# First attention of an eight-core transformer kernel: the sparse mask of three key tiles moves from TensorE to GpSimd

## The chip, the cores and the metric

One Trainium2 chip, all 8 cores, no traffic between them. Every core computes the first layer's attention for all four batches and from then on mostly its own part of the output. The metric is the device time of the slowest core in microseconds. Engines are named TensorE (PE; its weight loads PEld), VectorE (DVE), ScalarE (ACT), GpSimd (POOL) and SyncE (SP).

## The reference

Four layers run one after the other. Only the attention of the first one matters here: sixteen heads of size 16, 512 tokens, four batches. Each query may look at the 64 keys before or at its position that have the highest key score; early queries, with fewer than 64 keys behind them, have their own position repeated.

```python
def _L0_attn_ref(x, Wq, bq, Wk, bk, Wv, bv, Wo, bo, Wks, bks):
    q = (x @ Wq.T + bq).reshape(B, T, nh, hs).transpose(0, 2, 1, 3)
    ...                                             # k and v alike
    key_scores = x @ Wks + bks
    causal = pos[None, :] <= pos[:, None]
    masked = jnp.where(causal[None], key_scores[:, None, :], -jnp.inf)
    _, top_k_idx = jax.lax.top_k(masked, 64)
    top_k_idx = jnp.minimum(top_k_idx, pos[None, :, None])
    ...
    logits = jnp.einsum('bhtd,bhtkd->bhtk', q, sparse_k) * scale
    probs = jax.nn.softmax(logits, axis=-1)
    out = jnp.einsum('bhtk,bhtkd->bhtd', probs, sparse_v)
    return out.transpose(0, 2, 1, 3).reshape(B, T, C) @ Wo.T + bo
```

## The kernel before

`attention` is one function that runs three times in the kernel; here it is the first use, with `mask="sparse"`, B = 4, `LEAD=8`, `SHIFT_AT=1`. Its work is cut into 16 steps, n = 4b + g, of one batch b and one group g of four heads (`GH`). In each step there are four tiles kt of 128 keys. TensorE makes scores twice. `rows` (L783) makes them with queries on the partitions, for the maximum of each query; it runs eight tiles (`LEAD`) ahead, so two steps. VectorE adds the mask and takes the maximum in one instruction per head (`maxima`, L1118). `columns` (L800) makes them with keys on the partitions, for tile kt only for the queries from kt*128 on (512, 384, 256 and 128 columns), with the shift by the maximum built in by extra rows of the operands. TensorE then adds the transposed mask, which holds 0 or -1e30, by a matmul with the identity (L803), and in tile 0 a small constant for repeated positions (`c.fold`, L806; its counterpart in the rows is L789). ScalarE takes the exp into `pt` (L1459): one instruction a head in tiles 0 and 1, one for two heads in tile 2, one for four in tile 3, so 11 a step. `values` (L821) multiplies by the values and accumulates all four tiles in bank 7.

The order is written out by hand on each engine. TensorE's loop goes over tiles and in them over heads: `columns`, then `rows_ahead`, and after the third head's columns the `values` of the tile before, so products come one tile late and the last of a step in tile 0 of the next. After the tile comes `between_tiles`: value projections of the next batch in steps g = 0, the counting and the transposes of its mask in g = 1, query and key projections in g = 2 and 3, and the output of the batch before. VectorE follows the same order with its own `between_tiles`: with g = 0 it runs `comparison` for each tile (L1045, L1049, L1053 to L1057), which compares the key scores with each other, with g = 1 `mask_tile` (L1063). PSUM banks 0 to 3 go round among rows, 4 to 6 among columns; TensorE waits for the reader of the bank it takes. ScalarE copies bank 7 out (`sums_out`, L1391) after tile 0's exps of the next step. `spread_rows` (L1139) is VectorE's copy of the shifts into the queries.

The mask: `counts` makes for each query tile q the number of higher keys by matmuls of a 0/1 comparison with ones and a triangle (L718), plus 1024 for future keys by a matmul of `c.future` (L720), all 512 columns wide; `mask_tile` turns it into 0 or -1e30; `mask_transposes` (L728) turns it round and ScalarE's `mask_copy` (L1376) puts it as bf16 into `maskt`.

GpSimd has little to do in this attention: `spread` copies the values of the next step (L1505) and `add_bias` adds the output bias to the residual (L1523, two instructions in each step with g = 3). In the last layer's attention it also zeroes future keys by a select (L1514), one tile before their product.

Of the kernel before, what the change touches and what calls it, by code (L numbers as in the profile page):

```python
# [149 lines left out]
class ConstantMaker:  # L150
# [7 lines left out]
    def gpsimd(self, pool):  # L158
# [343 lines left out]
def attention(k, c, name, h, src, pre, w, out_mode, mask, x=None, ctx_out=None, more=None, load_here=False, then=None,  # L502
# [11 lines left out]
    tri = sparse or causal  # L514
    row, col = attention_slots(sparse, tri, B, LEAD, SHIFT_AT)
# [15 lines left out]
            ("qs", NG * GH * T, BF16), ("ks_", NG * GH * T, BF16), ("pt", 2 * GH * T, F32), ("selb", GH, BF16),  # L531
# [8 lines left out]
    if sparse:  # L540
        bufs += [("maskb", 2 * TPB * T, BF16), ("maskt", 2 * TPB * T, BF16), ("ksr", T, F32), ("kcol", TPB, F32),
                 ("junk", P, F32), ("eq", P, F32), ("gb", TPB * T, BF16)]
    with stage(k, name, sems, bufs) as s:
# [5 lines left out]
        pt = [s["pt"][:, i * G:(i + 1) * G] for i in range(2)]  # L549
# [12 lines left out]
        if sparse:  # L562
            maskb = [s["maskb"][:, i * TPB * T:(i + 1) * TPB * T] for i in range(2)]
            maskt = [s["maskt"][:, i * TPB * T:(i + 1) * TPB * T] for i in range(2)]
# [92 lines left out]
        def _(pe):  # L657
# [54 lines left out]
            def counts(b, q):  # L712
# [62 lines left out]
            def rows(x, t, j):  # L775
# [12 lines left out]
                if fold:  # L788
                    mm = nc.tensor.matmul(s.ps[:, bank, o:o + P], c.fold[:, :], c.lnm[:, 0:P], start=False, stop=True)  # L789
# [3 lines left out]
            def columns(x, kt, j):  # L793
# [7 lines left out]
                                      qs[x.g][:, j * T + q0:(j + 1) * T], start=True, stop=not sparse)  # L801
# [3200 lines left out]
```

## Time and profile before

| what | value |
|---|---|
| time of three runs | median 991.91 us (991.62 to 993.72) |
| profiled execution, span of the slowest core | 1032.7 us (cores: 1011.3 to 1032.7); the page lists no other time of this execution |
| busy share of the span | PE 89%, PEld 48%, DVE 66%, ACT 41%, POOL 7% |
| first attention | 75.7 to 404 us of the span; its step loop 140 to 400 us |

The page gives one profiled execution. Busy time counts a matmul from its start to a modelled end, and matmuls overlap: what one costs is the distance from its start to the next one's start. "Idle before" an instruction is the time its engine stood still in front of it, with the instruction that released it.

### The profile page before, as it was taken

Reading aid. Unit: us, or ns where it says so; the run is one execution under the profiler, and the core shown is the slowest. Engines: PE = TensorE matmul, PEld = TensorE weight load, DVE = VectorE, ACT = ScalarE, POOL = GpSimd, SP = SyncE. Lnnn points to the kernel's source line nnn. Section 1 sums busy time; section 2 is a strip of 40 time slices with the busy share of each in tenths; the row PEclk is TensorE's granted clock in tenths of the full one; section 3 lists DMA queues with packets and bytes.
Section 4 is the critical chain, followed back from the end, with each engine's and each line's share of the span. In section 5 each row is a group of like instructions: output and inputs, shape, how many; then the busy total and the mean of one; then the engine's idle time right before and its main releaser. Section 6 shows DMA issues by size and latency. Waiting matters only on the chain. (4 is left out here: it accounts for less than half of the span.)

```text
span 1032.7 us, 12923 instructions; the slowest of 8 cores (1011.3 to 1032.7 us)
## 1 busy us (share of the span) xinstructions
PE 914.4 (89%) x4469; PEld 495.7 (48%) x4469; DVE 678.0 (66%) x1711; ACT 423.9 (41%) x727; POOL 74.3 (7%) x149
## 2 busy tenths in 40 slices
PE   5997899999989999999917979979988999997786
PEld 4884354455445454444404422344465566443465
DVE  1785878687697965785987579276442677473373
ACT  0132535535535553235784427610223321555234
POOL 1101000101001010000000102010000000022100
PEclk9998888888899999888866889999998888888898
DMA  8831623222232300000000373030000000460000
GB/s 224 248 114 39 168 43 63 63 68 55 63 71 52 77 2 1 1 31 16 0 0 21 84 188 117 1 123 0 1 1 1 26 15 1 110 176 1 2 1 11
DMA packets 38053, 58.83 MB, mean 57 GB/s; under 512 B 5333, under 2 KB 27619, under 8 KB 37604
## 3 DMA queue, kind: packets, MB, share of 16 engines
q1 hardware_dynamic: 37988, 58.00, 21.9%
q8 instruction: 36, 0.59, 0.2%
q14 instruction: 29, 0.24, 0.1%
HBM read 45.93 MB, written 12.06 MB: 56 GB/s over the span
## 5 line engine op out<-in xcount | busy, mean ns | idle before, releaser
L1459 ACT ACTIVATE a_pt<-a_ps 128x512 f32<-128x512 f32 (+1 forms) x284 | 152.2, 572 | 159.2 <-PE a_ps L803 88.0
L783 PE MATMUL a_ps<-a_ks_,a_qs 96*128 96x512 bf16 (+3 forms) x384 | 129.3, 339 | 8.5 <-DMA a_ks_<-a_scratch 5.9
L1118 DVE CUSTOM_DVE_ANT_0 a_ps<-a_ps,a_maskb 128x128 f32<-128x128 f32 (+3 forms) x256 | 119.6, 518 | 25.1 <-PE a_ps L789 16.4
L800 PE MATMUL a_ps<-a_qs,a_ks_ 128*128 128x512 bf16 (+3 forms) x384 | 123.5, 332 | 5.3 <-DVE a_qs L1139 3.1
L821 PE MATMUL a_ps<-a_pt,a_vsb 128*32 128x512 f32 (+3 forms) x768 | 82.3, 502 | 10.5 <-POOL a_pt L1514 8.6
L141 PE MATMUL a_ps<-identb 128*128 128x512 bf16 x291 | 84.9, 407 | 2.2 <-PEq L99 2.2
L1123 DVE TENSOR_REDUCE a_nmf<-a_ps 128x1 f32<-128x512 f32 (+3 forms) x108 | 66.8, 666 | 26.4 <-PE a_ps L786 15.1
L800 PEld LDWEIGHTS a_ps<-a_qs,a_ks_ 128*128 128x128 bf16 x384 | 38.3, 101 | 88.2 <-ACT a_pt L1459 36.9
L803 PE MATMUL a_ps<-a_maskt,identb 128*128 128x512 bf16 (+3 forms) x256 | 80.6, 317 | 0.0
L690 PE MATMUL a_ps<-a_xfb,a_wqk 128*128 128x512 f32 x96 | 51.6, 688 | 8.0 <-DVE a_wks L1215 6.5
L783 PEld LDWEIGHTS a_ps<-a_ks_,a_qs 96*128 96x128 bf16 x384 | 39.9, 104 | 38.3 <-issue 11.4
L2017 PE MATMUL f0u_ps<-f0u_xfb,a_rows 128*128 128x512 f32 x96 | 50.1, 687 | 0.7 <-ACT f0u_xfb L1952 0.7
L2017 PE MATMUL f0u_ps<-f0u_xfb,f_up 128*128 128x512 f32 x96 | 50.6, 699 | 0.0
L2418 PE MATMUL m_r_ps<-m_wq,m_r_xfb 128*128 128x512 f32 x96 | 43.4, 613 | 4.2 <-DVE m_r_prod L2763 4.2
L141 PEld LDWEIGHTS a_ps<-identb 128*128 128x128 bf16 x291 | 29.5, 103 | 34.8 <-issue 17.1
L297 PE MATMUL tok_ps<-tok_wall,tok_x0b 128*128 128x256 f32 x128 | 30.5, 402 | 12.3 <-DVE tok_wall L277 12.3
L1146 DVE RECIPROCAL a_rden<-a_ps 128x16 f32<-128x16 f32 x24 | 6.1, 255 | 50.6 <-PE a_ps L840 50.6
L1014 DVE SCALAR_TENSOR_TENSOR a_rb<-a_ps,a_bqk,a_hib 128x512 f32<-128x512 f32 x24 | 18.0, 751 | 28.0 <-ACT a_hib L1366 20.2
L1118 DVE DVE_READ_ACCUMULATOR2_ANT a_nmf<- 128x1 f32 x256 | 35.5, 139 | 0.3
L2017 PEld LDWEIGHTS f0u_ps<-f0u_xfb,f_up 128*128 128x128 f32 x96 | 21.4, 223 | 29.0 <-issue 27.2
L690 PEld LDWEIGHTS a_ps<-a_xfb,a_wqk 128*128 128x128 f32 x96 | 19.9, 217 | 30.4 <-issue 30.0
L1505 POOL COPY a_vsb<-a_v 128x256 f32<-128x256 f32 x24 | 9.7, 406 | 339.1 <-PE a_ps L821 294.2
(508 smaller groups left out, 1643.8 us busy)
## 6 DMA issues: line engine op xcount, KB each, us to landing
a_qs<-a_scratch SPq DMA_DIRECT2D x24, 192.0 KB, 3.9
a_ks_<-a_scratch SPq DMA_DIRECT2D x24, 192.0 KB, 4.5
tok_x1b<-in_xT SPq DMA_DIRECT2D x2, 2048.0 KB, 12.5
a_scratch<-a_hib SPq DMA_DIRECT2D x24, 128.0 KB
a_scratch<-a_midb SPq DMA_DIRECT2D x24, 128.0 KB
a_scratch<-a_lob SPq DMA_DIRECT2D x24, 128.0 KB
a_qs<-a_scratch SPq DMA_DIRECT2D x24, 128.0 KB, 4.7
a_ks_<-a_scratch SPq DMA_DIRECT2D x24, 128.0 KB, 4.8
```

Source lines behind the costliest of these rows:

```text
L141: k.nc.tensor.matmul(s.ps[:, bank, :], c.identb[:, :], c.identb[:, None, :].to_broadcast([P, TPB, P]), start=True, stop=True)
L297: mm = nc.tensor.matmul(s.ps[:, t % 4, 0:C], xs[b % 2][:, a * T + j * P:a * T + (j + 1) * P], s["wall"][:, a * C:(a + 1) * C], start=a == ...
L690: mm = nc.tensor.matmul(s.ps[:, bank, :], w.wqk[:, i * 2 * C + QK_ORDER[m] * P:i * 2 * C + (QK_ORDER[m] + 1) * P], xf[:, i * T:(i + 1) * T ...
L783: mm = nc.tensor.matmul(s.ps[:, bank, o:o + W], qs[x.g][0:R, j * T + t * P:j * T + (t + 1) * P], ks[x.g][0:R, j * T:j * T + W], start=True ...
L800: mm = nc.tensor.matmul(s.ps[:, bank, o:o + W], ks[x.g][:, j * T + kt * P:j * T + (kt + 1) * P], qs[x.g][:, j * T + q0:(j + 1) * T], start ...
L803: mm = nc.tensor.matmul(s.ps[:, bank, o:o + W], c.identb[:, :], maskt[x.bp][:, kt * T + q0:(kt + 1) * T], start=False, stop=kt > 0)
L821: mm = nc.tensor.matmul(s.ps[32 * j:32 * j + 32, 7, q0:T], vs[x.par][:, (kt * GH + j) * 32:(kt * GH + j + 1) * 32], pt[kt % 2][:, j * T + ...
L1118: one = nc.vector.tensor_tensor_reduce(scores, scores, m, 1.0, -3e38, ALU.add, ALU.max, nm[x.par][:, first + jj:first + jj + 1])
L1123: nc.vector.tensor_reduce(nm[x.par][:, first:first + n_], scores, AX.X, ALU.max).then_inc(s["mx"], 1)
L1459: nc.scalar.activation(to, copy_rows(s.ps[:, bank, 0:heads * (T - q0)], T - q0), ACT.Exp).then_inc(s["ex"], 1)
L2017: mm = nc.tensor.matmul(s.ps[:, 2 + n % 6, :], wt[:, i * FF + m * P:i * FF + (m + 1) * P], xf[b][:, i * T:(i + 1) * T], start=i == 0, stop ...
L2418: mm = nc.tensor.matmul(s.ps[:, 4 + 2 * (n % 2) + u, :], xf[b % 2][:, i * T + j * P:i * T + (j + 1) * P], wq[:, i * 3 * EH + q * EH + u * ...
```

## The change

In the first attention only (the other two have `LAG` 1, and for them all is as before):

- `columns`: only tile 0 still gets the mask by a matmul, from `maska`. For tiles 1 to 3 ScalarE's `mask_copy` writes relu(1 + mask), which is 1 or 0, as int32 into `maskt`, and after the exp GpSimd multiplies the float's bits, read as an integer, by it (`hide_unchosen`): 4 instructions of 384 columns, 2 of 2x256, 1 of 4x128 each step.
- `values` waits for that multiply and comes two tiles late instead of one (`LAG = 2`); `pt` has three buffers instead of two. The sums of a step are copied out after tile 1's exps of the next.
- `rows`: the constant of repeated positions is no longer added.
- `counts` and `mask_tile` work on the columns up to the query tile's end; the 1024 is added on the diagonal block alone, so `c.future` shrinks from 2048 to 128 columns and one select.

```diff
-        for t in range(TPB):
-            cols = slice(t * T, (t + 1) * T)
-
-            nc.gpsimd.affine_select(out=c.future[:, cols], in_=c.future[:, cols], compare_op=ALU.is_ge,
-                                    fill=1024.0, base=t * P, pattern=[[-1, T]], channel_multiplier=1)
+        nc.gpsimd.affine_select(out=c.future[:, :], in_=c.future[:, :], compare_op=ALU.is_ge,
+                                fill=1024.0, base=0, pattern=[[-1, P]], channel_multiplier=1)
...
+    LAG = 2 if sparse else 1
+    KEPT = sum(T - i * P for i in range(1, TPB))
...
+        def kept(bp, kt, q0):
+            end = sum(T - i * P for i in range(1, kt + 1))
+            return maskt[bp][:, end - (T - q0):end]
+
+        def weights_of(n, kt):
+            return pt[(TPB * n + kt) % (LAG + 1)]
+
+        def hidden(n, kt):
+            parts = sum(GH // per_bank(i) for i in range(1, TPB))
+            return parts * n + sum(GH // per_bank(i) for i in range(1, kt + 1))
...
+                W = (q + 1) * P
                 for j in range(q + 1):
-                    nc.tensor.matmul(s.ps[:, bank, :], c.tri[:, :] if j == q else c.onesb[:, :],
-                                     s["gb"][:, j * T:(j + 1) * T], start=j == 0, stop=False)
-                nc.tensor.matmul(s.ps[:, bank, :], c.identb[:, :], c.future[:, q * T:(q + 1) * T],
+                    nc.tensor.matmul(s.ps[:, bank, 0:W], c.tri[:, :] if j == q else c.onesb[:, :],
+                                     s["gb"][:, j * T:j * T + W], start=j == 0, stop=False)
+                nc.tensor.matmul(s.ps[:, bank, q * P:W], c.identb[:, :], c.future[:, :],
                                  start=False, stop=True).then_inc(s["sc"], 1)
...
-                if fold:
-                    mm = nc.tensor.matmul(s.ps[:, bank, o:o + P], c.fold[:, :], c.lnm[:, 0:P], start=False, stop=True)
...
-                                      qs[x.g][:, j * T + q0:(j + 1) * T], start=True, stop=not sparse)
-                if sparse:
-                    mm = nc.tensor.matmul(s.ps[:, bank, o:o + W], c.identb[:, :],
-                                          maskt[x.bp][:, kt * T + q0:(kt + 1) * T], start=False, stop=kt > 0)
-                    if kt == 0:
-                        mm = nc.tensor.matmul(s.ps[:, bank, 0:P], c.fold[:, :], c.lnm[:, 0:P], start=False, stop=True)
+                                      qs[x.g][:, j * T + q0:(j + 1) * T], start=True, stop=not sparse or kt > 0)
+                if sparse and kt == 0:
+                    nc.tensor.matmul(s.ps[:, bank, :], c.identb[:, :], maska[x.bp], start=False, stop=False)
+                    mm = nc.tensor.matmul(s.ps[:, bank, 0:P], c.fold[:, :], c.lnm[:, 0:P], start=False, stop=True)
...
+                if sparse and kt:
+                    pe.wait_ge(s["msk"], hidden(x.n, kt))
...
-                            if kt:
-                                values(x_, kt - 1)
+                            if kt >= LAG:
+                                values(x_, kt - LAG)
                             elif before is not None:
-                                values(before, TPB - 1)
+                                values(before, TPB + kt - LAG)
...
-                one = nc.vector.tensor_scalar(maskb[b % 2][:, q * T:(q + 1) * T], s.ps[:, bank, :], 63.5, NEG, ALU.is_ge,
+                W = (q + 1) * P
+                one = nc.vector.tensor_scalar(maskb[b % 2][:, q * T:q * T + W], s.ps[:, bank, 0:W], 63.5, NEG, ALU.is_ge,
...
+                if kt == 0:
+                    nc.scalar.copy(maska[b % 2], s.ps[:, bank, :]).then_inc(s["ex"], 1)
+                    return
+                if b >= 2 and kt == 1:
+                    act.wait_ge(s["msk"], hidden(NG * (b - 1) - 1, TPB - 1))
+                nc.scalar.activation(kept(b % 2, kt, kt * P), s.ps[:, bank, kt * P:T], ACT.Relu,
+                                     bias=c.ones[:, 0:1]).then_inc(s["ex"], 1)
...
-                    if 4 * n + kt >= 2:
-                        act.wait_ge(s["ov"], 4 * n + kt - 1)
+                    if TPB * n + kt > LAG:
+                        act.wait_ge(s["ov"], TPB * n + kt - LAG)
...
-                    if kt == 0 and before is not None:
+                    if kt == LAG - 1 and before is not None:
                         sums_out(before)
...
+            def hide_unchosen(x, kt):
+
+                heads = per_bank(kt)
+                q0 = kt * P
+                for part in range(GH // heads):
+                    pool.wait_ge(s["ex"], exp_slot(x.n, kt, part * heads) + 1)
+                    block = copy_rows(weights_of(x.n, kt), T).bitcast(I32)[:, part * heads:(part + 1) * heads, q0:T]
+                    keep = kept(x.bp, kt, q0)[:, None, :].to_broadcast([P, heads, T - q0])
+                    nc.gpsimd.tensor_tensor(block, block, keep, ALU.mult).then_inc(s["msk"], 1)
...
+                    if sparse and kt:
+                        hide_unchosen(x_, kt)
                     if kt < 2 and x_.g == 3:
                         add_bias(x_.b, kt)
```

## Rows read from the trace of the kernel before

**Rows 1.** The page, busy tenths in 40 slices of the span

```profile
PE   5997899999989999999917979979988999997786
...
PEclk9998888888899999888866889999998888888898
```

**Rows 2.** Waits of TensorE, 140 to 400 us: total, times, longest (us)

```profile
PE a_ps L783 <- DVE a_nmf L1118: 2.1, 3, 1.0
```

**Rows 3.** Busy time by step, core 7 (steps 0, 4, 8, 11, 12, sum)

```profile
core 7: us, PE busy (x) PEld busy (x) DVE busy (x) ACT busy (x) POOL busy (x), PEclk, DMA share, GB/s
140.10:160.50 20.40, 20.35 (x131) 11.09 (x132) 15.09 (x59) 8.97 (x16) 0.45 (x1) 0.81 0.14 28
...
217.10:234.70 17.60, 17.50 (x114) 9.48 (x113) 15.30 (x60) 7.22 (x15) 0.45 (x1) 0.81 0.32 69
...
295.75:311.80 16.05, 14.95 (x114) 8.30 (x113) 14.84 (x58) 7.04 (x15) 0.40 (x1) 1.00 0.35 66
...
342.95:355.70 12.75, 11.55 (x98) 5.69 (x96) 12.49 (x47) 6.91 (x15) 0.40 (x1) 1.00 0.40 73
355.70:366.80 11.10, 11.10 (x98) 5.73 (x96) 10.21 (x46) 6.80 (x14) 0.40 (x1) 1.00 0.23 60
...
sum 260.00, PE 253.62 PEld 131.41 DVE 196.94 ACT 129.36 POOL 15.99; mean PE 15.85 PEld 8.21 DVE 12.31 ACT 8.08 POOL 1.00
```

**Rows 4.** Timeline of TensorE at full clock: start, duration (us), engine, line, tiles

```profile
321.94 0.22 PE L803 MATMUL a_ps<-a_maskt,identb 128*128 128x128 bf16 x1
321.99 0.38 PE L783 MATMUL a_ps<-a_ks_,a_qs 96*128 96x512 bf16 x1
...
329.42 0.32 PE L803 MATMUL a_ps<-a_maskt,identb 128*128 128x384 bf16 x1
329.58 0.27 PE L783 MATMUL a_ps<-a_ks_,a_qs 96*128 96x256 bf16 x1
```

**Rows 5.** Groups of GpSimd by shape, whole span: busy us, mean ns, idle before

```profile
L1514 POOL TENSOR_SCALAR_AFFINE_SELECT a_pt<-a_pt 128x256 f32<-128x256 f32 x32 | 12.9, 411 | 48.4 <-ACT a_pt L1459 48.4
L1523 POOL TENSOR_TENSOR h<-h,a_rows 128x512 f32<-128x512 f32 x8 | 10.4, 1322 | 6.8 <-PE a_ps L803 6.8
...
L2216 POOL TENSOR_TENSOR h<-h,a_beta 128x512 f32<-128x512 f32 x2 | 2.9, 1482 | 7.0 <-issue 7.0
...
L3690 POOL TENSOR_TENSOR h<-h,i_x 128x256 f32<-128x256 f32 x2 | 1.4, 714 | 6.9 <-issue 6.9
```

**Rows 6.** Timeline of GpSimd in the step loop

```profile
184.46 2.94 POOL L1523 TENSOR_TENSOR h<-h,a_rows 128x512 f32<-128x512 f32 x2 [6.78 <-PE a_ps L803]
...
254.07 2.50 POOL L1523 TENSOR_TENSOR h<-h,a_rows 128x512 f32<-128x512 f32 x2
```

**Rows 7.** Timeline in step 0: first exps of tile 1, product of tile 2

```profile
145.77 1.54 ACT L1459 ACTIVATE a_pt<-a_ps 128x384 f32<-128x384 f32 x3 [2.10 <-PE a_ps L803]
...
155.30 0.74 PE L821 MATMUL a_ps<-a_pt,a_vsb 128*32 128x256 f32 x8
```

**Rows 8.** Groups of VectorE by shape, 140 to 400 us

```profile
L1139 DVE COPY a_qs<-a_mrow 32x2048 bf16<-32x2048 bf16 x16 | 11.6, 722 | 0.5
...
L1049 DVE SCALAR_TENSOR_TENSOR a_eq<-a_ksr,a_kcol,before 128x128 f32<-128x128 f32 x12 | 4.2, 353 | 0.4
```

**Rows 9.** Timeline of VectorE, alone and beside GpSimd's adds

```profile
63.02 0.96 DVE L1568 SCALAR_TENSOR_TENSOR early_nat<-early_p,early_t 128x768 f32<-128x768 f32 x1
...
185.08 1.19 DVE L1139 COPY a_qs<-a_mrow 32x2048 bf16<-32x2048 bf16 x1
...
254.69 0.33 DVE L1118 CUSTOM_DVE_ANT_0 a_ps<-a_ps,a_maskb 128x128 f32<-128x128 f32 x1
...
255.43 1.95 DVE L1568 SCALAR_TENSOR_TENSOR early_nat<-early_p,early_t 128x768 f32<-128x768 f32 x1
```

**Rows 10.** Timeline of ScalarE and TensorE in the last step

```profile
391.22 0.58 ACT L1391 COPY a_osb<-a_ps 128x512 f32<-128x512 f32 x1
391.69 1.28 ACT L1459 ACTIVATE a_pt<-a_ps 128x384 f32<-128x384 f32 x3
...
399.63 0.43 PE L821 MATMUL a_ps<-a_pt,a_vsb 128*32 128x128 f32 x8 [0.75 <-ACT a_pt L1459]
```

More of the change, by code:

```diff
@@ L27 @@
 U32 = mybir.dt.uint32
+I32 = mybir.dt.int32
 I16 = mybir.dt.int16
@@ L540, in attention @@
     if sparse:
[L541 removed]
+        bufs += [("maskb", 2 * TPB * T, BF16), ("maskt", 2 * KEPT, I32), ("maska", 2 * T, BF16), ("ksr", T, F32), ("kcol", TPB, F32),
                  ("junk", P, F32), ("eq", P, F32), ("gb", TPB * T, BF16)]
@@ L548, in attention @@
         ks = [s["ks_"][:, i * G:(i + 1) * G] for i in range(NG)]
-        pt = [s["pt"][:, i * G:(i + 1) * G] for i in range(2)]
+        pt = [s["pt"][:, i * G:(i + 1) * G] for i in range(LAG + 1)]
         nm = [s["nmf"][:, i * TPB * GH:(i + 1) * TPB * GH] for i in range(2)]
@@ L563, in attention @@
             maskb = [s["maskb"][:, i * TPB * T:(i + 1) * TPB * T] for i in range(2)]
-            maskt = [s["maskt"][:, i * TPB * T:(i + 1) * TPB * T] for i in range(2)]
+            maskt = [s["maskt"][:, i * KEPT:(i + 1) * KEPT] for i in range(2)]
+            maska = [s["maska"][:, i * T:(i + 1) * T] for i in range(2)]
         def normed(b):
@@ L781, in rows @@
                 o = j % per_slot * W
-                fold = sparse and t == 0
                 mm = nc.tensor.matmul(s.ps[:, bank, o:o + W], qs[x.g][0:R, j * T + t * P:j * T + (t + 1) * P],
-                                      ks[x.g][0:R, j * T:j * T + W], start=True, stop=not causal and not fold)
+                                      ks[x.g][0:R, j * T:j * T + W], start=True, stop=not causal)
                 if causal:
@@ L822, in values @@
                                           vs[x.par][:, (kt * GH + j) * 32:(kt * GH + j + 1) * 32],
-                                          pt[kt % 2][:, j * T + q0:(j + 1) * T], start=kt == 0, stop=kt == TPB - 1)
+                                          weights_of(x.n, kt)[:, j * T + q0:(j + 1) * T], start=kt == 0, stop=kt == TPB - 1)
                 mm.then_inc(s["ov"], 1)
@@ L939, in _ @@
             end = Step(CORE_STEPS - 1)
-            values(end, TPB - 1)
+            for kt in range(TPB - LAG, TPB):
+                values(end, kt)
             left = col_bank(col["att", B - 1, 1] + 1)
@@ L1375, in mask_copy @@
                 bank = wait_slot(col["mask", b, kt])
-                nc.scalar.copy(maskt[b % 2][:, kt * T + kt * P:(kt + 1) * T], s.ps[:, bank, kt * P:T]
-                               ).then_inc(s["ex"], 1)
+                if kt == 0:
[5 more added lines that the diff above has]
+                                     bias=c.ones[:, 0:1]).then_inc(s["ex"], 1)
             def att_copy(b, i):
@@ L1457, in _ @@
                         bank = wait_slot(col["exp", n, kt, part])
-                        to = copy_rows(pt[kt % 2], T)[:, part * heads:(part + 1) * heads, q0:T]
+                        to = copy_rows(weights_of(n, kt), T)[:, part * heads:(part + 1) * heads, q0:T]
                         nc.scalar.activation(to, copy_rows(s.ps[:, bank, 0:heads * (T - q0)], T - q0), ACT.Exp
@@ L3910, in build @@
                 c.before, c.future = (ctx.enter_context(nc.sbuf_tensor(n, [P, cols], BF16))
-                                      for n, cols in (("before", P), ("future", TPB * T)))
+                                      for n, cols in (("before", P), ("future", P)))
                 w = attention_weights(k, ctx, "a0", sparse=True)
```

4 lines of the change are left out of this document (2 added, 2 removed).

## The prediction

> **What bounds the kernel now.** I read the profile from coarse to fine. The slices of the page [rows 1] place the granted clock; the waits of TensorE [rows 2] say whether it ever stands still in the first attention (140 to 400 us of the span); the table of busy time by step [rows 3] says how close VectorE is behind it. There are 16 steps (batch b, head group g, n = 4b + g), and I cut them where ScalarE copies the finished sums, which begins each step's second tile.
>
> TensorE waits for nothing worth counting: its longest named wait inside the 260 us sums to 2.1 us [rows 2], and it is busy 253.6 of 260 us [rows 3]. VectorE is busy 196.9. So TensorE sets the pace and a removed matmul is worth its whole pitch, until VectorE is next. By step that margin differs: step 0 has TensorE 20.35 against VectorE 15.09, step 4 17.50 against 15.30, step 8 14.95 against 14.84 in 16.05 us, step 11 11.55 against 12.49 in 12.75, step 12 11.10 against 10.21 [rows 3]. Steps with g = 0 carry the key comparisons on VectorE. Steps 8 and 11 already belong to VectorE. The granted clock is 0.81 of 2.4 GHz in steps 0 and 4 and 1.00 in step 8 [rows 3]; it rises in step 7.
>
> Durations are from the slowest core's execution, 1032.7 us of span, 4.1% above the 991.91 us median. All cores run the first attention alike up to 400 us there, so I take the sum over unchanged.
>
> **What TensorE loses.** Pitch from start to start at full clock: a 384-column mask matmul is 0.16 us (329.42 to 329.58), a 128-column one 0.05 (321.94 to 321.99) [rows 4]; that is 0.42 us per 1000 columns, so 256 columns are 0.11. Per step go 12 mask matmuls (4 x 384, 4 x 256, 4 x 128 = 3072 columns) and the 4 folds of 128 in the row scores (512): 3584 columns, 1.50 us at 1.00, 1.85 at 0.81. Counting falls from 7168 columns a batch to 4352: 1.2 us, 1.45 at 0.81, three times inside the loop. Steps 1 to 7 give 7 x 1.85 = 13, step 0 1.85, steps 8 to 14 7 x 1.5 = 10.5, counting 4.1: 29.5 us. Step 15 I treat as the tail below. The counting of batch 0, the narrower mask tiles on VectorE and the constants lie before the loop; the constants' shorter GpSimd work is covered by the token mixer's matmuls. I count 0 there, at most 2 us gained.
>
> **Where VectorE takes over.** Not gained: step 4 0.3 us (TensorE would need 15.7, VectorE 15.3 and gaps), step 8 1.0 (floor 14.84 plus about 0.7 of gaps), step 11 1.4 (nothing can be gained), step 12 0.8. That is 3.5; 26 us are left.
>
> **What GpSimd gains to do.** Per step 7 integer multiplies, 4 of 384 columns and 3 of 512 (2 x 256 and 4 x 128). No row has an integer multiply. The nearest is the two-input float add: 1.32 us for 512 columns, 1.25 each back to back (2.50 for two), 0.71 for 256 [rows 5, 6], so 2.1 ns a column and 0.98 us for 384. Ends from rows: the one-input select, 0.41 us for 256 columns, so about 0.8 for 512, below; the slowest two-input add, 1.48, above [rows 5]. I take the add: same two streams in, one out. A step costs 4 x 0.98 + 3 x 1.25 = 7.7 us, with the copy 8.1, with the bias adds of g = 3 10.6, against steps of 11 to 20 us. GpSimd is not the bound at that price; its latency is covered by the second tile of lag: in the shortest steps (10 us, tiles of 2.4) the product of tile 1 comes up two tiles and three heads on, 5.8 us after tile 1 starts, and GpSimd is done with it after some 4.7.
>
> **First call.** The first two-input add of this stage started 6.78 us after GpSimd's previous instruction ended, although what it needed was long there; later ones follow at once [rows 6], and another stage's add has 7.0 us of "issue" before it [rows 5]. I read it as code loading. It now falls into step 0: the first 384-column exp ends at 146.3, the multiplies start at 153.1 and tile 1 is masked at 157.0, while TensorE is at that place of the next-but-one tile at 155.3, less 1.2 saved by then [rows 7]. Stall 3, and about 1 more at the next product: minus 3.9. The Trainium skill (GPSIMD Engine Reference, Instruction dispatch) puts the first call after loading at about 6 us; the trace agrees with 6.78.
>
> **The shared port.** VectorE's copy into the queries takes 0.72 us on average but took 1.19 when it started inside a GpSimd add; a VectorE instruction with two inputs in SBUF that takes 0.96 alone took 1.95, ending when the add had ended plus its own time. The masked maximum, one input in PSUM, ran inside the same add at its usual 0.33 [rows 8, 9]. So VectorE instructions with two SBUF inputs (and that copy) wait for the running GpSimd instruction to end. That is what speaks against this change. The comparisons are of this kind: three of their instructions per tile, 12 a step with g = 0, 36 in the loop, some 0.35 us each [rows 8]. GpSimd is busy from the second tile's first exp for 7.7 us, which meets about 2.5 of a step's 4 comparisons. Each then waits some 0.5 + 0.8 + 0.4 = 1.7 us (what is left of a 1.0 to 1.25 us multiply each time). That is 4.3 us in each of steps 4 and 8, where VectorE has no slack left; in step 0 it lies in the stall above. The query copy and the splits cost about 0.5 in each of steps 7, 11 and 12. Together minus 10. The ends are 0 and every one of the 24 in steps 4 and 8 waiting a full 1.25: 30.
>
> The same rule stands in the Trainium skill (SBUF — State Buffer, the single rule on the shared port pair): an exclusive lock, held for a whole instruction. Without it the sum would be that of the rival "free port" below.
>
> **Tail and ScalarE.** In step 15 the exps of tile 1 start at 391.69, the last product at 399.63 [rows 10]. Now GpSimd has from 392.1: 3.9, a bias add 1.25, 2.5, 1.25, so 401.0: minus 1.5, and the 1.5 of that step is not gained. The sums' copy moves behind tile 1's exps; TensorE reaches the next accumulation in bank 7 some 1.1 us after its last columns of tile 1 (about 2500 columns of other work), ScalarE needs an exp 0.5 and a copy 0.58 [rows 10] and may be an exp behind. Steps without extra work there (g = 0, last batch) may lose 0.3 each: minus 1.5. The mask copies become activations with bias of the same size on an engine busy 129 of 260 us: 0 (ScalarE has 7 us free a step should its table be reloaded). ScalarE's other waits are for products that are as late as before in tile order.
>
> **Sum.** 26 - 3.9 - 10 - 1.5 - 1.5 = 9.1 us, with the batch-0 part some 10: 991.9 - 10 = **982 us**.
>
> **Rivals.**
> 1. Free port (0.15). The waits of VectorE overlap its waits for TensorE anyway, or GpSimd yields. For: the comparisons have 1 to 2 us of slack in steps 0 and 4. Against: the 1.95 us row. Time: 982 - 10 = 972.
> 2. GpSimd becomes the bound (0.27; slower end). The integer multiply is not the float add: a 32-bit product can need more than one pass. At 1.5 times the price a step is 11.5 + 0.4 us (14.4 for g = 3): steps 12 to 14 grow to 12, the tail by 4, the stall of step 0 by 2, and the 16 steps sum to 261, no change: this is the point from which it decides. At 2 times it is 15.7 us a step, 18.2 with bias adds: steps 9, 10 and 11 to 14 take 15.7 to 18.2, the tail 9 more, sum 287: 991.9 + 26 = 1018. For: no row of this operation. Against: the two streams in alone give the add's price. I give 0.07 to about 1.5 times (992) and 0.20 beyond.
> 3. The lock costs more than its share (0.10): at 30 instead of 10 us, 1002. It decides from 19 us on. For: GpSimd's queue is never empty for 7.7 us, so VectorE may lose every round. Against: GpSimd must also queue behind VectorE.
> 4. Clock (0.03). With less TensorE work the clock stays at 1.00 in steps 0 to 6, whose TensorE-bound 133 us would shrink by up to 19%: about 960. It fell before this stage, in the fourth slice (77 to 103 us), with TensorE 7 tenths busy, and stayed down with it at 8 and 9 [rows 1], so less work alone hardly lifts it.
>
> **Chances.** The forecast itself 0.45, its own range 976 to 988. Less than 0.2% (2 us) cannot be told from no change. Faster: 0.45 + 0.15 + 0.03 = 0.63. Same 0.07. Slower 0.30. The range 967 to 1008 leaves out the clock case and the doubled multiply.
>
> **What would show it.** GpSimd: seven multiplies a step, mean about 1.1 us; above 1.7 it is rival 2, with TensorE waiting for them in steps 9 to 14. Step table: steps 1, 5, 9 shorter by 2.5 to 3, steps 2 and 6 by 1.8, steps 4 and 8 longer by 2 to 4 with the comparisons' instructions at 0.8 us and more instead of 0.35; if these stay at 0.35 it is rival 1. TensorE: one wait of about 3 us for GpSimd in step 0, and one at the end of step 15. After the first attention nothing differs. Any of: multiplies at the price of the add and steps 4 and 8 not longer, or TensorE waiting for GpSimd in most steps, would make the forecast wrong.

## The result and the profile after

The changed kernel takes 1007.64 us (median of 4 runs, 1007.00 to 1008.03) against 991.76 before (4 runs): ratio 1.0148, interval 1.0126 to 1.0170. On another chip (e5 below) it was 1.019 (1.0101 to 1.0279). The forecast was 982 us and "faster"; the change made the kernel 15.9 us (1.5%) slower, just inside the upper end of the range (1008).

On the page of after, TensorE is busy 849.4 us (914.4 before, in the throttled execution of [rows 3]), GpSimd went from 74.3 to 200.2 and VectorE from 678.0 to 696.1, though the change gives VectorE nothing to do.

```profile
PE 849.4 (84%) x4213; PEld 457.9 (46%) x4213; DVE 696.1 (69%) x1711; ACT 421.4 (42%) x727; POOL 200.2 (20%) x258
```

Busy time by window, core 0 of after: steps 0, 1, 4, 7, 8, 15 and the sum answer to [rows 3]; the first rows are single microseconds inside step 4. A step's row ends where ScalarE copies the step's sums out, and with `LAG` 2 that copy stands one tile later. So a row of a kernel with the later product starts and ends about a tile later than the same row of before (row 0 ends later, row 15 is shorter by it); the sum of all rows is not touched by this.

```profile
core 0: us, PE busy (x) PEld busy (x) DVE busy (x) ACT busy (x) POOL busy (x), PEclk, DMA share, GB/s
227.00:228.00 1.00, 0.30 (x3) 0.00 (x0) 1.00 (x2) 0.95 (x3) 1.00 (x2) 1.00 0.00 0
228.00:229.00 1.00, 0.00 (x0) 0.00 (x0) 0.97 (x2) 0.33 (x1) 1.00 (x2) 1.00 0.00 0
...
230.00:231.00 1.00, 1.00 (x9) 0.15 (x8) 0.96 (x5) 0.00 (x0) 0.77 (x1) 0.50 0.00 0
...
147.05:170.93 23.88, 19.72 (x123) 10.12 (x121) 20.95 (x70) 10.23 (x20) 10.82 (x11) 0.86 0.17 34
170.93:187.98 17.05, 14.72 (x105) 6.08 (x105) 15.54 (x50) 9.10 (x20) 7.48 (x8) 0.90 0.23 46
...
226.52:246.04 19.52, 15.33 (x95) 7.66 (x95) 18.44 (x61) 6.93 (x14) 9.78 (x10) 0.83 0.21 42
...
281.95:302.40 20.45, 17.42 (x101) 7.83 (x102) 18.94 (x58) 9.11 (x19) 9.61 (x10) 1.00 0.49 119
302.40:321.53 19.13, 15.09 (x95) 7.38 (x95) 18.58 (x61) 6.93 (x14) 9.77 (x10) 0.82 0.20 42
...
395.14:403.57 8.43, 6.12 (x54) 3.20 (x53) 3.11 (x12) 2.77 (x6) 7.81 (x8) 1.00 0.01 2
sum 256.52, PE 222.31 PEld 106.49 DVE 218.84 ACT 126.72 POOL 146.00; mean PE 13.89 PEld 6.66 DVE 13.68 ACT 7.92 POOL 9.12
```

The pacemaker has changed. In steps 4 and 8 VectorE is busy 18.4 and 18.6 of 19.5 and 19.1 us while TensorE stands for 4; over the loop TensorE stands for 34 us. Groups of after by shape, core 0, 147 to 404 us:

```profile
L1543 POOL TENSOR_TENSOR a_pt<-a_pt,a_maskt 128x384 int32<-128x384 int32 x64 | 65.0, 1044 | 96.8 <-ACT a_pt L1477 96.8
L1543 POOL TENSOR_TENSOR a_pt<-a_pt,a_maskt 128x512 int32<-128x512 int32 x48 | 63.4, 1327 | 50.9 <-ACT a_pt L1477 50.9
...
L1130 DVE CUSTOM_DVE_ANT_0 a_ps<-a_ps,a_maskb 128x512 f32<-128x512 f32 x56 | 37.1, 720 | 0.3
...
L1151 DVE COPY a_qs<-a_mrow 32x2048 bf16<-32x2048 bf16 x15 | 19.1, 1275 | 0.5
...
L1032 DVE TENSOR_TENSOR a_lob<-a_rb,a_midb 128x512 bf16<-128x512 f32 x8 | 7.4, 931 | 0.1
...
L1060 DVE SCALAR_TENSOR_TENSOR a_eq<-a_ksr,a_kcol,before 128x128 f32<-128x128 f32 x12 | 6.1, 511 | 0.4
...
L1101 DVE TENSOR_REDUCE a_top<-h 128x1 f32<-128x256 f32 x12 | 4.8, 401 | 0.0
...
L1066 DVE TENSOR_SCALAR a_gb<-a_ksr,a_kcol 128x384 bf16<-128x384 f32 x3 | 3.4, 1148 | 0.0
```

The multiply has the price of the float add (1044 and 1327 ns; [rows 5] give 1322 for 512 columns). The masked maxima, which read PSUM, are as quick as ever (720 ns; 721 in the undisturbed trace of before, e12 below), and so are the reductions of one input in SBUF (L1101: 401 ns in both). Two other kinds of work inside SBUF became slower: the copy into the queries takes 1275 ns where [rows 8] have 722, the comparison's two-input instruction (L1060) 511 where they have 353. The wait of TensorE that was 2.1 us in all in [rows 2], for a maximum of VectorE before a bank is free, is now its longest; the wait for GpSimd is small:

```profile
PE a_ps L795 <- DVE a_nmf L1130: 23.2, 21, 2.6
...
PE a_ps L831 <- POOL a_pt L1543: 2.1, 2, 1.5
```

Timeline of after, core 0: the first multiply, one comparison and one copy of step 4, and the end of step 15.

```profile
150.70 1.64 ACT L1477 ACTIVATE a_pt<-a_ps 128x384 f32<-128x384 f32 x4 [1.41 <-PE a_ps L810]
...
151.28 5.30 POOL L1543 TENSOR_TENSOR a_pt<-a_pt,a_maskt 128x384 int32<-128x384 int32 x5 [42.05 <-ACT a_pt L1477]
...
225.47 5.30 POOL L1543 TENSOR_TENSOR a_pt<-a_pt,a_maskt 128x384 int32<-128x384 int32 x5 [6.44 <-ACT a_pt L1477]
...
225.62 1.01 DVE L1060 SCALAR_TENSOR_TENSOR a_eq<-a_ksr,a_kcol,before 128x128 f32<-128x128 f32 x1
...
226.55 1.15 DVE L1066 TENSOR_SCALAR a_gb<-a_ksr,a_kcol 128x384 bf16<-128x384 f32 x1
...
227.62 1.07 DVE L1068 SCALAR_TENSOR_TENSOR a_gb<-a_ksr,a_kcol,a_eq 128x128 bf16<-128x128 f32 x1
...
229.66 0.36 PE L795 MATMUL a_ps<-a_ks_,a_qs 96*128 96x384 bf16 x1 [2.35 <-DVE a_nmf L1130]
...
232.92 1.27 POOL L1543 TENSOR_TENSOR a_pt<-a_pt,a_maskt 128x512 int32<-128x512 int32 x1 [2.15 <-ACT a_pt L1477]
...
233.24 1.50 DVE L1151 COPY a_qs<-a_mrow 32x2048 bf16<-32x2048 bf16 x1
...
401.87 0.64 PE L831 MATMUL a_ps<-a_pt,a_vsb 128*32 128x256 f32 x8 [1.49 <-POOL a_pt L1543]
403.09 0.43 PE L831 MATMUL a_ps<-a_pt,a_vsb 128*32 128x128 f32 x8 [0.59 <-POOL a_pt L1543]
```

Five multiplies stand back to back, and three VectorE instructions in a row lose a round each (1.01, 1.15, 1.07 us). The maximum behind them is late, and TensorE stands for 2.35 us. The Trainium skill (SBUF — State Buffer, Who interferes with whom) says that whoever issues first holds the shared port pair for its whole instruction; by that rule the three should each take about a multiply's length (5.30 us for five), and they do.

### The profile page after: what moved, and what is told of

It reads as the page before. It is cut to its first block and busy times, and to the rows that moved or that the text cites. A ratio compares the mean times of both kernels' runs of the same rounds, so it can differ in the third digit from the quotient of the medians.

```text
span 1005.6 us, 12566 instructions; the slowest of 8 cores (996.8 to 1005.6 us)
## 1 busy us (share of the span) xinstructions
PE 849.4 (84%) x4213; PEld 457.9 (46%) x4213; DVE 696.1 (69%) x1711; ACT 421.4 (42%) x727; POOL 200.2 (20%) x258
## 5 line engine op out<-in xcount | busy, mean ns | idle before, releaser
L1477 ACT ACTIVATE a_pt<-a_ps 128x512 f32<-128x512 f32 (+1 forms) x284 | 148.4, 571 | 153.9 <-PE a_ps L810 124.7
L1543 POOL TENSOR_TENSOR a_pt<-a_pt,a_maskt 128x384 int32<-128x384 int32 (+1 forms) x112 | 128.0, 1165 | 147.7 <-ACT a_pt L1477 147.7
L795 PE MATMUL a_ps<-a_ks_,a_qs 96*128 96x512 bf16 (+3 forms) x384 | 123.2, 326 | 31.0 <-DVE a_nmf L1130 23.2
L810 PE MATMUL a_ps<-a_qs,a_ks_ 128*128 128x512 bf16 (+3 forms) x384 | 116.2, 318 | 6.1 <-DVE a_qs L1151 3.8
L1135 DVE TENSOR_REDUCE a_nmf<-a_ps 128x1 f32<-128x512 f32 (+3 forms) x108 | 65.8, 664 | 25.0 <-PE a_ps L798 15.2
L702 PE MATMUL a_ps<-a_xfb,a_wqk 128*128 128x512 f32 x96 | 46.7, 631 | 8.2 <-DVE a_wks L1227 6.6
L2047 PE MATMUL f0u_ps<-f0u_xfb,f_up 128*128 128x512 f32 x96 | 44.9, 633 | 0.0
L2047 PE MATMUL f0u_ps<-f0u_xfb,a_rows 128*128 128x512 f32 x96 | 42.7, 602 | 0.7 <-ACT f0u_xfb L1982 0.7
L295 PEld LDWEIGHTS tok_ps<-tok_wall,tok_x0b 128*128 128x128 f32 x128 | 28.1, 221 | 18.0 <-DVE tok_wall L275 13.2
L307 ACT COPY h<-tok_ps 128x256 f32<-128x256 f32 x16 | 6.0, 372 | 66.9 <-PE tok_ps L295 66.9
L2448 PEld LDWEIGHTS m_r_ps<-m_wq,m_r_xfb 128*128 128x128 f32 x96 | 19.3, 203 | 27.3 <-issue 24.0
## 6 DMA issues: line engine op xcount, KB each, us to landing
tok_x1b<-in_xT SPq DMA_DIRECT2D x2, 2048.0 KB, 12.4
```

The lines of the kernel that those rows point to most:

```text
L295: mm = nc.tensor.matmul(s.ps[:, t % 4, 0:C], xs[b % 2][:, a * T + j * P:a * T + (j + 1) * P], s["wall"][:, a * C:(a + 1) * C], start=a == ...
L702: mm = nc.tensor.matmul(s.ps[:, bank, :], w.wqk[:, i * 2 * C + QK_ORDER[m] * P:i * 2 * C + (QK_ORDER[m] + 1) * P], xf[:, i * T:(i + 1) * T ...
L810: mm = nc.tensor.matmul(s.ps[:, bank, o:o + W], ks[x.g][:, j * T + kt * P:j * T + (kt + 1) * P], qs[x.g][:, j * T + q0:(j + 1) * T], start ...
L1135: nc.vector.tensor_reduce(nm[x.par][:, first:first + n_], scores, AX.X, ALU.max).then_inc(s["mx"], 1)
L1477: nc.scalar.activation(to, copy_rows(s.ps[:, bank, 0:heads * (T - q0)], T - q0), ACT.Exp).then_inc(s["ex"], 1)
L1543: nc.gpsimd.tensor_tensor(block, block, keep, ALU.mult).then_inc(s["msk"], 1)
```

## The experiments

I read each by its loop: from the first exp to the last copy of the sums, the 16 steps of [rows 3]. The granted clock differed between the cores in several of them, above all in e0 to e3, and on their chip the kernel before itself took 1037 us (median of 7); so of e0 to e3 I use the loops alone, and compare loops of cores at the same clock. Loops at clock 1.00 agree within 0.1 us between cores (in e7 within 0.4), and e1 and e8, the same kernel on two chips, show 239.1 both times.

**e5: the changed kernel again**

> The changed kernel once more, beside runs of the kernel before on the same chip, to read both at equal clock: on the chip of the first four experiments, cores of the kernel before needed 245.8 us for the step loop at a granted clock of 0.98 and 259 at 0.90. Theory port: the changed kernel's loop needs about 254 us at 1.00 and hardly more at 0.90, as VectorE sets its pace; so over cores of equal mean clock it is 5 to 12 us slower than before, and least so at the low clock. Theory clock: at equal mean clock it is equal or faster, and the whole loss is a lower clock of the changed kernel.

Ratio 1.019 and loops of 256.1 to 256.8 us on all eight cores, at granted clocks of 0.94 and 0.95. The loss repeats.

**e0 and e12: the kernel before again**

> The kernel before once more, for a second profiled execution of it: the first one lasted 1032.7 us against a median of 992, so its later stages and its clock may not be those of the timed runs. Theory clock (the changed kernel loses time because the clock of TensorE falls in other places, the token mixer among them): the token mixer's matmuls run at full clock here and end about 5 us earlier than in the changed kernel, and the step loop lasts 255 to 260 us as in the first profile. Theory port (VectorE is slowed by GpSimd's hold on the shared port and sets the pace): the span is near 990, the token mixer looks as in the changed kernel, and the step loop is 15 us or more shorter than the changed kernel's 256.5 us.

> The kernel before, unchanged, for another trace: its profiled executions so far had the loop at a granted clock of 0.90 (260 us) on most cores and at 0.98 on two (245.8), while the median of its runs on that chip is nearer to what the second kind gives. If the relief that I forecast (26 us of the loop) was read from a throttled execution, this trace shows loops of 240 to 246 us at 0.98 to 1.00 with a span near 985 to 990; if a loop of 256 to 260 us is its usual one, it stands again on most cores with a span of 1010 or more.

e0 had loops near 259.5 at clock 0.90, but 245.8 on a core at 0.98. e12 (span 986.1 us) settles it, core 0:

```profile
143.16:160.75 17.59, 16.82 (x128) 9.42 (x126) 14.56 (x58) 8.89 (x16) 0.40 (x1) 1.00 0.20 40
...
210.39:226.43 16.04, 14.95 (x114) 8.29 (x113) 14.83 (x58) 7.03 (x15) 0.40 (x1) 1.00 0.39 77
...
sum 242.54, PE 233.24 PEld 123.07 DVE 196.08 ACT 128.00 POOL 15.71; mean PE 14.58 PEld 7.69 DVE 12.26 ACT 8.00 POOL 0.98
```

Groups of VectorE in e12, core 0, for comparison with those of after:

```profile
L1139 DVE COPY a_qs<-a_mrow 32x2048 bf16<-32x2048 bf16 x15 | 10.4, 691 | 0.5
...
L1049 DVE SCALAR_TENSOR_TENSOR a_eq<-a_ksr,a_kcol,before 128x128 f32<-128x128 f32 x12 | 4.2, 352 | 0.4
...
L1055 DVE TENSOR_SCALAR a_gb<-a_ksr,a_kcol 128x384 bf16<-128x384 f32 x3 | 1.2, 414 | 0.0
```

Undisturbed, the loop of before is 242.5 us, not the 260 of [rows 3], and step 4 has TensorE 14.95 against VectorE 14.83, not 17.50 against 15.30. TensorE was hardly ahead at all in the steps with g = 0.

**e1 and e8: narrow counting and no fold, nothing else**

```diff
-                    nc.tensor.matmul(s.ps[:, bank, :], c.tri[:, :] if j == q else c.onesb[:, :],
-                                     s["gb"][:, j * T:(j + 1) * T], start=j == 0, stop=False)
+                    nc.tensor.matmul(s.ps[:, bank, 0:W], c.tri[:, :] if j == q else c.onesb[:, :],
+                                     s["gb"][:, j * T:j * T + W], start=j == 0, stop=False)
...
-                if fold:
-                    mm = nc.tensor.matmul(s.ps[:, bank, o:o + P], c.fold[:, :], c.lnm[:, 0:P], start=False, stop=True)
```

> The kernel before with only the narrow counting, the narrow mask tiles, the small future block and without the fold in the row scores; TensorE still adds all masks, GpSimd has nothing new. TensorE loses 512 columns a step and 2816 columns a batch: at full clock 16 x 0.21 + 4 x 1.2 = 8 us. Theory port: all of the loss of 16 us comes from the multiplies, so this is faster, 984 to 988 us. Theory clock: less TensorE work moves the clock, not faster, 990 to 1000.

> Before plus the narrow counting and without the row fold: TensorE adds every mask, GpSimd masks nothing (the same kernel as e1_narrow_no_fold). If the loop's 239.1 us at clock 1.00, read there against about 245 us of before, is a real gain of VectorE's and TensorE's small edits, the kernel is 5 to 7 us faster than before (ratio 0.993 to 0.995) and every core that is at clock 1.00 shows a loop of 239 us. If the 6 us were the chip's doing, the ratio is 1.00.

Core 0 of e8:

```profile
sum 239.11, PE 226.96 PEld 119.21 DVE 193.45 ACT 126.55 POOL 16.58; mean PE 14.18 PEld 7.45 DVE 12.09 ACT 7.91 POOL 1.04
```

Loop 239.1 us, 3.4 less than before; I had expected 5 to 7, from a loop of 245.8 that was not at full clock. The time of e8 was 0.9992 of before (0.9978 to 1.0006): of the 3.4 us it shows 0.8, at most 2.2. Where the rest stays was not found.

**e14: the value product two tiles late, every mask still on TensorE**

To the changed kernel `by_matmul(n)` is added: in the steps for which it is true, TensorE adds the mask of tiles 1 to 3 as before and GpSimd does nothing. Here, in e6, e9 and e13 it picks different steps.

```diff
+        def by_matmul(n):
+            return True
```

> The value product two tiles late and the narrow counting, but TensorE adds every mask and GpSimd masks nothing. It parts the order of the work from the relief of TensorE. Between e8 (239.1, value product one tile late) and e2 (230.2, TensorE adds one mask of four, GpSimd nearly silent): if the order matters little, the loop is 236.5 to 238.5 us (e9's steps 0 to 11 are 193.1 us, those of e8 194.7) and the time 0.995 to 0.998 of before; the relief of TensorE is then the 6 to 8 us left to e2. If the later value product costs something, 240 or more.

Core 0, sum of the steps:

```profile
sum 235.08, PE 225.33 PEld 119.34 DVE 192.49 ACT 126.69 POOL 16.43; mean PE 14.08 PEld 7.46 DVE 12.03 ACT 7.92 POOL 1.03
```

Loop 235.1, ratio 0.9913 (0.9839 to 0.9987). The order alone gives 4.0 us, more than I expected.

**e2: the multiplies cut to one column**

```diff
-                    block = ...[:, part * heads:(part + 1) * heads, q0:T]
+                    block = ...[:, part * heads:(part + 1) * heads, q0:q0 + 1]
```

The kernel masks only the first column of each tile, all waits stay.

> The changed kernel with each multiply of GpSimd cut to its first column a head; the other columns keep their unmasked weights. All waits, the lag of two tiles and the third buffer stay. Theory port: VectorE is free again, 965 to 980 us, its query copy back at 0.7 us from 1.24. Theory late (the two-tile lag, the third buffer and the extra waits cost the time): about as slow as the changed kernel, 995 to 1008.

Core 0, at clock 1.00:

```profile
sum 230.24, PE 208.12 PEld 102.34 DVE 191.36 ACT 126.61 POOL 39.80; mean PE 13.01 PEld 6.40 DVE 11.96 ACT 7.91 POOL 2.49
```

So 17 us less of TensorE (225.3 to 208.1) are worth 4.8 us of time. I read this as TensorE's relief running into VectorE and into the order. And full multiplies add 26.3 us (230.2 to 256.5), while VectorE's busy time grows by 27.5 (191.4 to 218.8). TensorE's wait for a maximum, 23.2 us in after, is 9.7 here:

```profile
PE a_ps L795 <- DVE a_nmf L1130: 9.7, 16, 1.0
```

**e3: the kernel before, with the same number of multiplies whose result nobody reads**

```diff
+                    nc.gpsimd.tensor_tensor(s["dmc_"][...], s["dma_"][:, 0:W], s["dma_"][:, 0:W], ALU.mult)
```

> The kernel before, with seven integer multiplies a step added on GpSimd, of the changed kernel's sizes and released by the same exps, on a buffer that nobody reads or waits for. Theory port: VectorE loses its 20 us or more of waiting here too, but TensorE still has its mask matmuls and sets part of the pace, so 10 to 25 us slower than before: 1002 to 1017. Theory late: nobody waits for these instructions, so within 2 us of before.

At clock 1.00 the loop is 252.3 us, 9.8 over e12; the comparison's first instruction takes 508 ns, the copy 968. GpSimd harms a kernel that reads nothing of it, but by 9.8 us, not 26. VectorE's busy time grew by 12.9 us there (196.1 to 209.0). Two reasons are at hand, not tested apart: TensorE is busy 233.3 of 252.3 us and covers part of VectorE's waits, and these multiplies were shorter (866 and 1071 ns).

**e4 and e7: another GpSimd instruction in the place of the multiply**

```diff
-                    nc.gpsimd.tensor_tensor(block, block, keep, ALU.mult)
+                    nc.gpsimd.memset(s["dmc_"][...], 1.0)                    # e4, twice each
+                    nc.gpsimd.affine_select(out=block, in_=block, ...)       # e7
```

e4 and e7 do not apply the mask of tiles 1 to 3.

> The changed kernel with each multiply replaced by two memsets (460 or 600 bf16 columns each) of about the same length together, into a buffer of their own; the weights stay unmasked, the waits stay. GpSimd then writes and reads nothing. Theory port, reading half: VectorE's instructions with two inputs in SBUF are back at 0.35 us (they were 0.51), the query copy may still wait; loop at full clock 232 to 240 us. Theory any GpSimd work: as the changed kernel, 250 us or more.

> The changed kernel with each multiply replaced by a select that keeps everything, of the same block: one input in SBUF instead of two, about 0.6 and 0.75 us instead of 1.04 and 1.33; the weights stay unmasked. GpSimd's busy time falls to about 0.57. Theory port: VectorE's excess falls about in that proportion, loop at full clock 240 to 246 us; if one-input instructions do not block, 231 as with one column.

Groups of VectorE in e4, core 3:

```profile
L1151 DVE COPY a_qs<-a_mrow 32x2048 bf16<-32x2048 bf16 x15 | 16.1, 1072 | 0.5
...
L1060 DVE SCALAR_TENSOR_TENSOR a_eq<-a_ksr,a_kcol,before 128x128 f32<-128x128 f32 x12 | 4.2, 352 | 0.4
...
L1066 DVE TENSOR_SCALAR a_gb<-a_ksr,a_kcol 128x384 bf16<-128x384 f32 x3 | 2.4, 801 | 0.0
```

There are two kinds of wait. Beside an instruction of GpSimd that only writes, the two-input comparison is free again (352 ns), but the copy still waits (1072) and so does a scalar comparison from float to bf16 (801 for 414). The rule of the same section of the Trainium skill has both halves: two inputs in SBUF contend only with a GpSimd instruction that reads SBUF, a copy in the faster two-port mode with any; here the trace agrees. The loops of e4 are 240.7 to 243.5 us at nearly the multiplies' GpSimd time (131 of 146 us), ratio 1.0021 (1.0005 to 1.0036): 10.5 us or more over e2, above the 232 to 240 that I expected if only reading did harm. So the copies and scalar instructions alone make a good part of the loss (VectorE is busy 9.4 us longer than in e2). The select, one input instead of two (544 and 660 ns, 81 us of GpSimd), costs 3.6 us over e2, less than expected: loop 233.8, ratio 0.9967 (0.9930 to 1.0003). There the copy takes 732 ns and the comparison 385, and VectorE is busy 6.2 us longer than in e2.

**e6 and e13: GpSimd silent where VectorE compares, and busy only there**

```diff
+        def by_matmul(n):
+            return n % NG == 0 and n // NG + 1 < B          # e6: TensorE masks steps 0, 4, 8
+            return not (n % NG == 0 and n // NG + 1 < B)    # e13: GpSimd masks those three alone
```

> The changed kernel, but in the three steps in which VectorE compares keys (g = 0, batches 0 to 2) TensorE adds the masks of tiles 1 to 3 as before and GpSimd is silent; ScalarE writes a bf16 mask beside the integer one. If the comparisons are where the time goes (my forecast had 8 of 10 us of the port's price there), the three steps get 2 to 4 us shorter each and the loop 7 to 10, to about 246 at full clock. If the price is spread over all steps (the query copy alone grew from 0.72 to 1.24 us in each of 16), it gains 3 us or less.

> The opposite of e6_matmul_where_compared: GpSimd multiplies only in steps 0, 4 and 8, where VectorE compares; TensorE adds the masks of all other steps. If the loss is what VectorE waits beside the multiplies in these three steps, they take 24, 19.7 and 19.6 us as in the changed kernel and the loop is 246 to 250 us (238 of e14 plus 4 to 5 in each of steps 4 and 8, 3 to 4 in step 0, less what TensorE is relieved of there, 1 to 2 each); the copies outside these steps are back at 722 ns. By the rival, that the loss is spread over all steps alike (its share 3/16, about 5 us), the loop is 243 or less.

Ratios 1.0043 (1.0028 to 1.0058) and 1.0109 (1.0018 to 1.0200). Steps of the cores 0, summed from their step tables (before is cut here where the others are, behind the exps of each step's second tile):

| us | steps 0, 4, 8 | 1-3, 5-7 | 9-15 | loop |
|---|---|---|---|---|
| before (e12) | 52.3 | 105.8 | 84.4 | 242.5 |
| e14, GpSimd masks nowhere | 50.5 | 101.9 | 82.6 | 235.1 |
| e2, multiplies of one column | 51.3 | 99.6 | 79.3 | 230.2 |
| e13, only in 0, 4, 8 | 63.8 | 101.2 | 82.6 | 247.6 |
| e6, not in 0, 4, 8 | 50.0 | 111.8 | 82.4 | 244.2 |
| changed | 62.5 | 112.0 | 82.0 | 256.5 |

The two halves add up: 247.6 + 244.2 - 235.1 = 256.7, against 256.5 measured. So the loss is not the comparisons' alone, on which most of my forecast for the port stood. Over e2 the multiplies cost 11.2 us in the three steps with comparisons, 12.4 in the six that prepare the next batch, 2.7 in the last seven.

**e10 and e11: filler against the lower clock**

In step 4 of after TensorE stands from 227.3 to 229.7, and from 230 on the granted clock is 0.50 (1.2 GHz; the row 230 to 231 above), until in 236 to 237 it rises. Steps 0 and 8 have the same low mean (0.86, 0.82). My second theory was that this doubles the harm.

```diff
+                if sparse and x.n < NG * (B - 1) and (x.n % NG == 0 or x.n == 1):
+                    for _ in range(1):          # e11: range(2)
+                        nc.tensor.matmul(...same score product, same bank...)
```

> The changed kernel, with each score product of key tiles written twice into the same bank in steps 0, 1, 4 and 8 (16 more matmuls in each, about 2.7 us of TensorE at full clock; the result is the same). It keeps TensorE from standing still for as long. If the lower granted clock after a standstill is what lengthens these steps, the clock stays near 1.00, steps 4 and 8 fall from 19.6 us to 17.5 to 18.3 (VectorE's own busy time) although TensorE has more to do, and the loop falls from 256 to 247 to 252. If VectorE's waits alone set their length, they stay at 19.5 or more and the loop at 256 or above.

> As e10, with two extra products for each (32 more matmuls in each of steps 0, 1, 4 and 8, about 5.3 us at full clock). By the theory of the granted clock, steps 4 and 8 stay at 17.5 to 18.5 with the clock at 1.00, even with 12.4 plus 5.3 us of TensorE in them; by the rival each is at 19.6 or longer, 21 or more where the clock still drops, since TensorE then has 15 plus 5 us to do.

e10, core 0, steps 4 and 7 and the sum:

```profile
227.54:245.45 17.91, 13.19 (x103) 6.82 (x103) 17.41 (x60) 6.93 (x14) 8.85 (x10) 1.00 0.24 45
...
281.36:303.32 21.96, 18.93 (x109) 8.61 (x110) 19.70 (x59) 9.35 (x19) 10.10 (x10) 1.00 0.46 112
...
sum 255.86, PE 221.57 PEld 108.15 DVE 217.23 ACT 127.41 POOL 144.10; mean PE 13.85 PEld 6.76 DVE 13.58 ACT 7.96 POOL 9.01
```

The clock stayed at 1.00 in step 4, and its row went from 19.52 to 17.91 as that theory wants. But the rows of steps 3 and 7, which hold the first two tiles of steps 4 and 8 and so half of their filler (8 matmuls more in each), grew by 1.0 and 1.5 us. The loop is 255.9 and the ratio 1.0152 (1.0129 to 1.0176), that of the changed kernel. So the loop that the theory wanted, 247 to 252, did not come: at a mean clock of 0.95, or of 0.99 with the filler, the length is the same. What the low clock costs alone is not parted from what the filler costs. The rows of steps 1, 4 and 8 became shorter by 1.1, 1.6 and 1.2 us; by that estimate up to about 4 of the 26.3 us may be the clock's, brought on by TensorE's standstills. e11 (loop 263.2, ratio 1.0217) pays for the added work, most of it in step 0 (28.1 us).

**e9: GpSimd only in steps 12 to 15**

```diff
+        def by_matmul(n):
+            return n // NG + 1 < B
```

> The changed kernel, but TensorE adds the masks of all key tiles in steps 0 to 11 (batches 0 to 2) and GpSimd multiplies only in steps 12 to 15, where VectorE has no comparison and no copies for a next batch. My theory (GpSimd costs where VectorE has two-port work, and is free elsewhere): steps 12 to 15 take 41.5 us as in the changed kernel against 44.4 with TensorE's masks, steps 4 and 8 14.9 each, and the loop is 233 to 237 us, 2 to 6 below e8. Rival (the loss belongs to the later value product or to the multiplies wherever they stand): no gain over e8, loop 239 or more.

Loop 234.6 on all cores, ratio 0.9939 (0.9922 to 0.9955): faster than both kernels. But e14, without any GpSimd mask, has 235.1. Steps 12 to 15 are 41.5 us as expected, against 41.6 in e14: steps 13 and 14 win 1.8, the tail loses 1.6. The gain of e9 is that of the order and the narrow counting, not of GpSimd. The 44.4 us that I set against them were rows of e8, which are cut a tile earlier; cut alike, e8 has 41.7 there.

## Why the prediction was wrong

The loops: 242.5 us before, 239.1 with narrow counting and no fold, 235.1 with the later value product, 230.2 with TensorE relieved of the masks, all at clock 1.00, and 256.5 with the multiplies (clock 0.95; 255.9 at 0.99 in e10). Term by term, as the prediction added them:

| us gained | forecast | measured |
|---|---|---|
| TensorE's relief (3.4 and 4.8) | 26 | 8.3 |
| later product, sums' copy, ScalarE | -1.5 | +4.0 |
| first call | -3.9 | none seen |
| shared port | -10 | -24.7 |
| tail | -1.5 | -1.6 |
| sum | +9.1 | -14.0 |

The time says -15.9; where the 1.9 us between lie was not found.

1. **TensorE's relief: mis-sized, 26 forecast, 8.3 measured.** The first failed step is "I take the sum over unchanged". The rows were from an execution with the loop at 260 us and TensorE at clock 0.81 in half of it; in an ordinary one it is 242.5 us, TensorE stands for 9.3 of them, and VectorE is at its heels. The 4.1% between the span and the median was the warning. At full clock TensorE's busy time fell by 25.1 us (233.2 to 208.1), near what the matmuls were priced at (29.5, half of it at the low clock); what was wrong is the margin before VectorE takes over: the cap was put at 3.5 us and took the greater part.
2. **The multiply's price: right.** 7 a step at a mean of 1165 ns against some 1.1 us; rival 2 (GpSimd the bound) did not happen, no wait of TensorE for GpSimd in steps 9 to 14 is worth counting.
3. **The shared port: mechanism right, 10 forecast, 24.7 measured** (the 26.3 that the multiplies add, less the tail's 1.6; up to about 4 of it may be the low clock behind TensorE's standstills). In steps 4 and 8 I had 4.3 each; over e2 they grew by 3.9 and 3.5. The other terms were wrong. The copy into the queries stood as part of 0.5 us in three steps; it runs once in each of 15 steps, lengthened from 691 ns (e12) to 1275: 15 x 0.58 = 8.8 us of VectorE, more than the three two-input instructions of all 12 comparisons. The maxima behind it come later by as much, and TensorE's row scores wait for them. The comparisons' two-input instructions are (511 + 529 + 386 - 352 - 346 - 282) x 12 = 5.4 us, the splits 1.9 (L1032, 8 times 931 for 689 in e14), the two-input add on the mask (L1080, 3 times 1051 for 217 ns) 2.5, and scalar instructions and casts most of the rest. A comparison that meets GpSimd was priced well: three instructions of 3.2 us in step 4 for 1.1 alone are 2.1 more, against 1.7. The step that failed is the list of what waits: it was drawn from instructions that had met one of the few GpSimd adds of before. Rival 3 (lock costs more, from 19 us on) named this size, at 0.10.
4. **First call: wrong, 3.9 forecast, none seen.** The first multiply starts 0.58 us after its first exp starts (150.70, 151.28), about the length of one exp. In before the gap of about 7 us stands before the first add ([rows 6], 7.02 in e12); in after that add has none, nor in e3, where a multiply also ran ahead of it; in e4 and e7, where no two-input instruction did, it is there (7.6 and 6.9). I infer that the load happens while GpSimd waits for the exp, 42 us idle, not when it is released; no row shows the load itself. Step 0 agrees: its row is 20.3 us in e14, without any multiply, 20.2 in e2, with short ones, and 21.5 in e12 when cut alike. The 3.7 more of after are the port's.
5. **Tail: right.** Step 15 takes 8.43 against 6.84 in e2 (1.6; forecast 1.5), with the two waits for GpSimd above (1.49 and 0.59).
6. **The later product and ScalarE's copy: wrong way.** They stood as 1.5 lost; the loop of e14 is 4.0 shorter than that of e8, not longer. What in the order gives this was not parted.
7. **Clock (rival 4): the other way round.** In an ordinary execution it was at 1.00 before the change already (e12), so there was nothing to win; in after it fell in new places, behind standstills of TensorE.

What I said would show it: with the rows of e12 cut alike (15.4 us for steps 4 and 8), steps 4 and 8 are longer by 4.1 and 3.7, which is met, at the upper end; the comparisons are at 0.8 us only in the tiles that met GpSimd (mean 511 ns). Steps 1, 5 and 9 were to be shorter by 2.5 to 3, steps 2 and 6 by 1.8: step 9 is shorter by 2.0 (14.85 for 16.8), the other four are longer (steps 1 and 5: 17.05 and 18.02 for 15.2 and 17.3). TensorE's wait of 3 us for GpSimd in step 0 isn't there. Neither of the two signs that I named for a wrong forecast came (multiplies at the add's price with steps 4 and 8 not longer; TensorE waiting for GpSimd in most steps): both looked for GpSimd as cheap or as the bound, and none for the copies on VectorE.

## What to carry to other kernels

Price an edit from an execution whose span is that of the median; from a throttled one every matmul, and above all the distance to the next engine, looks too large. Before work goes to GpSimd, list all VectorE instructions with two inputs in SBUF and all copies, casts and scalar instructions inside SBUF, count how many fall beside it, and charge each with up to one GpSimd instruction (the copies here lost 0.58 us on average, half a multiply). If VectorE is the next engine, this sum decides, and TensorE's relief counts for a part only, here 8.3 of 25.1 us. Before you compare stages of two kernels, see that both are cut at the same work. Try the parts apart: the two harmless edits alone (narrow counting, later product) gave 0.9913 (0.9839 to 0.9987) where the whole gave 1.0148.

## What the runs showed of the hardware

- A copy of 32x2048 bf16 waits beside a GpSimd instruction that only writes (691 to 1072 ns), a two-input comparison of 128x128 does not (352), and both wait beside one that reads (1275, 511). A reduction of one input in SBUF is not touched by either (401 ns in after, 402 in e4, 401 in e12).
- Three VectorE instructions in a row beside back-to-back multiplies took about a multiply's length each (225.62 to 228.69 above): each time the next multiply had gone ahead of the waiting VectorE.
- Behind 2.4 us of standstill TensorE's granted clock was 0.50 for some 6 us (230 to 237). With 16 filler matmuls a step it stayed at 1.00 and that row was 1.6 us shorter, but the loop, which then held the filler's work too, was not (255.9 for 256.5 us).
- An integer multiply of GpSimd costs what its float add costs in place (1327 and 1266 to 1322 ns for 512 columns), and 1071 in e3, where it reads one idle buffer twice and writes another.
